# Norm and main first layer of the second half in two pieces, and the left-over keys' scores behind their tile's other chunks

### Which function is being tuned?

```python
x = x + attention(layernorm(x), ctx)       # x: 1024 x 128, ctx: 6404 x 96, 16 heads of 8
x = x + ffn(layernorm(x))
# attention: q = xWq + bq, k = cWk + bk, v = cWv + bv; softmax(q k^T / sqrt(8)) v, then Wo + bo
# ffn(x):
#   main   = gelu(x @ W1m + b1m) @ W2m + b2m                 # 128 -> 512 -> 128
#   logits = mean(x, over the 1024 rows) @ w_gate + b_gate   # 8 experts, top 2
#   out    = a * main + (1 - a) * sum of gate_w * expert(x)  # each 128 -> 512 -> 128
```

### Which lines change?

The second half's variance, square root, refinement, scaling, transposes, copy out of PSUM and main first layer are made for tiles 4 and 5 (256 queries), then for tiles 6 and 7. The scores of the left-over keys are issued last in their tile. Their product with the values, which was four products of 32 rows and 9 columns, is one of 128 rows and 128 columns (the values of the other heads in it are zeros).

```diff
                 act.wait_ge(table_step, 2)
                 act.activation(scratch[:, :], ones[0:1, 0:1], ACT.Sqrt).then_inc(table_step, 1)
-                act.wait_ge(var_ready, 3)
-                act.activation(rstd[:, 1, QT // 2:QT], rstd[:, 0, QT // 2:QT], ACT.Sqrt).then_inc(std_ready, 1)
+                for a in range(2):
+                    r = slice(QT // 2 + 2 * a, QT // 2 + 2 * a + 2)
+                    act.wait_ge(var_ready, 3 + a)
+                    act.activation(rstd[:, 1, r], rstd[:, 0, r], ACT.Sqrt).then_inc(std_ready, 1)
...
-                act.wait_ge(xnT_psum, 2 * NHALF)
-                act.activation(xnT[:, BANK:NQ], bank(4), ACT.Copy, accum_out=msum[:, 1:2]).then_inc(xnT_ready, 1)
+                for a in range(2):
+                    act.wait_ge(xnT_psum, 2 * NHALF + a)
+                    act.activation(xnT[:, BANK + a * PAIR:BANK + (a + 1) * PAIR], bank(4 + a, P, PAIR), ACT.Copy,
+                                   accum_out=msum[:, 1 + 2 * a:2 + 2 * a]).then_inc(xnT_ready, 1)
...
                     for t in range(r.start, r.stop):
                         last = v.bn_stats(stats[:, t, :], xres[:, t, :])
-                variance(halves[1], last, link)
+                    variance(range(r.start, r.stop), last, link)
...
-                refine(halves[1], 3, tlink)
-                scale_rows(halves[1])
-
-                dve.wait_ge(xnT_ready, 2 * NHALF)
-                v.tensor_tensor(msum[:, 2:3], msum[:, 0:1], msum[:, 1:2], ALU.add).then_inc(msum_ready, 1)
+                for a in range(2):
+                    tiles = range(halves[1].start + 2 * a, halves[1].start + 2 * a + 2)
+                    refine(tiles, 3 + a, tlink)
+                    scale_rows(tiles)
+
+                dve.wait_ge(xnT_ready, 2 * NHALF + 1)
+                v.scalar_tensor_tensor(msum[:, 2:3], msum[:, 0:1], msum[:, 1:2], msum[:, 3:4], ALU.add, ALU.add).then_inc(msum_ready, 1)
...
-                for m, (n, j) in enumerate(CHUNKS[CPT * t:CPT * t + CPT]):
+
+                for m, (n, j) in sorted(enumerate(CHUNKS[CPT * t:CPT * t + CPT]), key=lambda chunk: chunk[1][1] is None):
                     last = scores(ps[t % NSB][:, m * BANK:(m + 1) * BANK], *STEPS[n], j)
...
-                    for j in range(GH):
-                        r = slice(QUAD * j, QUAD * (j + 1))
-                        last = mm(dst[QUAD * j:QUAD * j + V9, :], vtail[r, PASSES[p][0], QUAD * j:QUAD * j + V9],
-                                  probs_of(tile)[r, m * BANK:(m + 1) * BANK],
-                                  start=first, stop=last_one, skip_group_check=True)
+
+                    last = mm(dst[:, :], vtail[:, PASSES[p][0], :], probs_of(tile)[:, m * BANK:(m + 1) * BANK],
+                              start=first, stop=last_one, skip_group_check=True)
...
+                def xn_transpose_piece(a):
+                    for i in range(2):
+                        t = QT // 2 + 2 * a + i
+                        pe.wait_ge(xn_ready, QT + t + 1)
+                        last = tr(bank(4 + a)[:, i * P:(i + 1) * P], xn[:, t, :], ident[:, :])
+                    last.then_inc(xnT_psum, 1)
+
+                def first_main_piece(a, blocks):
+
+                    for cb in blocks:
+                        last = mm(bank(cb, P, BANK)[:, a * PAIR:(a + 1) * PAIR], w1m_sb[:, cb * P:(cb + 1) * P],
+                                  xnT[:, BANK + a * PAIR:BANK + (a + 1) * PAIR], start=True, stop=True)
+                        if a == 1:
+                            last.then_inc(hid_psum, 1)
...
-                xn_transpose(1, bank(4))
+                xn_transpose_piece(0)
                 pe.wait_ge(xnT_ready, 2 * NHALF)
-                first_layer(0, range(CB, CB + 1))
+                first_main_piece(0, range(2))
+                xn_transpose_piece(1)
+                first_main_piece(0, range(2, CB))
+                pe.wait_ge(xnT_ready, 2 * NHALF + 1)
+                first_main_piece(1, range(1))
                 pe.wait_ge(msum_ready, 1)
                 mm(po[1][0:1, 0:E], msum[:, 2:3], wg[:, :], start=True, stop=True).then_inc(logit_psum, 1)
-                first_layer(0, range(CB + 1, CB * NHALF))
+                first_main_piece(1, range(1, CB))
```

More of the change, by code:

```diff
@@ L629, in variance @@
                 r = slice(tiles.start, tiles.stop)
-                if tiles.stop == QT:
+                if tiles.stop > QT // 2:
                     v.tensor_scalar(rstd[:, 0, r], mv[:, r, 1], EPS, 0.25, ALU.add, ALU.mult).then_inc(var_ready, 1)
```

### What did one profiled run look like?

How to read it: one execution, slowest core, us unless ns; L and a number is a source line. 1 busy time by engine, 2 the same in 40 slices (tenths; PEclk the granted TensorE clock), 3 DMA queues, 4 the chain that set the end, 5 groups by cost and what they waited for, 6 DMA issues and landing times.

```text
span 769.8 us, 13393 instructions
## 1 busy us (share of the span) xinstructions
PE 729.1 (95%) x5418; PEld 220.2 (29%) x5418; DVE 612.2 (80%) x858; ACT 718.2 (93%) x575; POOL 22.2 (3%) x48
## 2 busy tenths in 40 slices
PE   8999989999999999999999999999999999999898
PEld 5543222222222222222222222222222223222457
DVE  4963287899969997899889997999899986986320
ACT  5988999999999999999999999999999999999761
POOL 5031000000000000000000000000000000000000
PEclk9999999999999999999999999999999999999999
DMA  5678000111110000111100000111100000000021
GB/s 196 189 227 236 2 1 2 35 35 35 37 34 1 1 1 17 36 35 35 52 2 1 1 1 18 35 40 46 37 1 1 1 1 2 1 1 1 1 55 30
DMA packets 18044, 28.53 MB, mean 37 GB/s; under 512 B 5287, under 2 KB 8733, under 8 KB 17981
## 3 DMA queue, kind: packets, MB, share of 16 engines
q1 hardware_dynamic: 12730, 23.71, 10.5%
q0 software_dynamic: 4032, 3.30, 1.6%
q10 hardware_dynamic: 1218, 0.64, 0.3%
HBM read 19.50 MB, written 8.13 MB: 36 GB/s over the span
## 4 chain that ended last, share of the span: by engine, by line
PE 69%; ACT 17%; issue 14%; DVE 0%; POOL 0%; ACTq 0%; POOLq 0%; DVEq 0%
PE po L1335 35%; PE ps L1239 19%; ACT region_ctx L544 12%; ACT probs_own L544 4%; PE ps L1348 2%; PE po L1114 2%; PE ps L1104 1%; PE po L1358 1%; PE po L1321 1%; PE po L1239 1%; PE ps L1092 1%; PE po L1216 1%; PE po L1120 1%; PE po L1186 0%; PE ps L1358 0%
## 5 line engine op out<-in xcount | busy, mean ns | idle before, releaser
L544 ACT ACTIVATE region_ctx<-ps 128x1536 f32<-128x1536 f32 x372 | 523.7, 1497 | 10.2 <-PE ps L1239 8.9
L1335 PE MATMUL po<-region_ctx,v 128*9 128x512 f32 x2220 | 386.0, 595 | 0.3 <-ACT region_ctx L544 0.3
L1239 PE MATMUL ps<-qst,region_k 32*128 32x512 f32 x1480 | 249.1, 492 | 31.8 <-ACT region_ctx L544 22.5
L1239 PEld LDWEIGHTS ps<-qst,region_k 32*128 32x128 f32 x1480 | 95.7, 181 | 400.6 <-ACT region_ctx L544 278.1
L1335 PE MATMUL po<-probs_own,v 128*9 128x512 f32 x740 | 191.0, 595 | 0.0
L544 ACT ACTIVATE probs_own<-ps 128x1536 f32<-128x1536 f32 x124 | 185.6, 1497 | 2.3 <-PE ps L1239 2.2
L939 DVE TENSOR_SCALAR region_kT<-po 128x512 f32<-128x512 f32 x120 | 82.5, 687 | 44.1 <-PE po L1239 43.4
L942 DVE SCALAR_TENSOR_TENSOR region_kT<-region_kT,po 128x512 f32<-128x512 f32 x120 | 81.9, 682 | 0.3
L980 DVE SCALAR_TENSOR_TENSOR dres<-region_kT,dres 128x1024 f32<-128x1024 f32 x60 | 73.5, 1225 | 1.9
L977 DVE SCALAR_TENSOR_TENSOR dres<-region_kT,dres 128x1024 f32<-128x1024 f32 x60 | 73.2, 1220 | 0.2
L971 DVE SCALAR_TENSOR_TENSOR region_kT<-region_kT 128x1024 f32<-128x1024 f32 x60 | 73.2, 1220 | 0.0
(11 more groups left out here) (221 smaller groups left out, 338.9 us busy)
## 6 DMA issues: line engine op xcount, KB each, us to landing
region_k<-k_dram SPq DMA_DIRECT2D x40, 320.0 KB, 3.3
k_dram<-kparts SPq DMA_DIRECT2D x18, 320.0 KB, 3.7
qst<-q_dram POOLq DMA_DIRECT2D x12, 128.0 KB, 9.5
region_ctx<-in_ctx SPq DMA_DIRECT2D x2, 624.0 KB, 9.6
q_dram<-dres POOLq DMA_DIRECT2D x2, 512.0 KB, 3.6
k_dram<-kparts SPq DMA_DIRECT2D x2, 322.0 KB, 7.0
region_ctx<-in_ctx SPq DMA_DIRECT2D x1, 576.0 KB, 7.8
xres<-in_x SPq DMA_DIRECT2D x1, 512.0 KB, 4.4
```

Source lines behind the costliest of these rows:

```text
L544: act.activation(probs_of(t)[:, 0:cols], ps[t % NSB][:, 0:cols], ACT.Exp, scale=ESCALE).then_inc(exp_ready, 1)
L1239: return mm(dst, kst[r, kt * P:(kt + 1) * P], qst[r, g, queries], start=True, stop=True)
L1335: last = mm(dst[QUAD * j:QUAD * j + V9, :], w, src, start=first, stop=last_one, skip_group_check=True)
```

### How fast was the old version?

| | |
|---|---|
| median of three runs | 771.94 us |
| the profiled execution | 771.85 us |
| span of the profile | 769.8 us |
| TensorE (PE) busy | 729.1 us, 95% |
| ScalarE (ACT) busy | 718.2 us, 93% |
| VectorE (DVE) busy | 612.2 us, 80% |
| chain that ended last, by engine | PE 69%, ACT 17%, issue 14% |
| ScalarE waiting for scores (L1239), in all | 8.9 us in 15 waits, and 2.2 us in 5 |

### What did the forecast say?

ScalarE's exponentials were taken to set the pace up to 720 us, TensorE nearly level, then a chain from norm to second layer. Gains of 0.6 + 0.6 + 0.85 = 2.05 us, taken as 1.9, gave 770.0 us, range 769.2 to 771.4.

### Did it help?

New time over old: 0.9982, so close to no change.

The kernel takes 770.72 us (median of 14 runs, 770.21 to 771.87) where the kernel before takes 772.03 us in the same rounds (14 runs, 771.57 to 772.91). The ratio is 0.9982 with a 95% interval of 0.9975 to 0.9989: 1.3 us less. The profiled execution took 770.73 us with a span of 768.7 us, beside 769.8 us before.

What follows compares the result with a forecast made beforehand.

Steps and rivals of the forecast that it cites:

- three gains of 0.6, 0.6 and 0.85 us: Loop: left-over scores last, 0.6 us; loop: left-over values product made whole, 0.6; behind the loop: first layer ending earlier, 0.85.
- the order of the scores: Loop, three tiles (passes 0, 3, 5): left-over scores last saves TensorE 0.43 us each; ScalarE's waits, about 0.6 us, go.
- The step that failed: Loop, left-over values step: two records of 0.43 us replace eight taking 0.97; 0.1 us each over eight steps, 0.6 us.
- The norm and first layer in pieces: Behind the loop: TensorE starts on the first piece alone, so the first layer ends 0.85 us before the earlier 734.41.
- The mechanism: Behind the loop: TensorE needs only the first piece; 0.86 us of work on it covers the second's norm and copy.
- TensorE's work in between: First layer after the 729.75 us copy: 0.86 us, transposes, 0.86 us more, then piece 1 from 731.7 to 733.55.
- One link of the path: Behind the loop, before the first layer: two transposes to 729.2 us, then the first piece's half copy to 729.75.
- The later choice of experts: Logits 0.65 us later; expert weights land by 736.7 us, before the second layer's end at 737.1; nothing handed back.
- The strongest way to the other side: ScalarE still sets loop time, TensorE stalls for the second refine, expert weights come late: 772.3 us; chance of slower 0.05.

### Why was the prediction right in sign, and where its sum was wrong?

The prediction was 770.0 us, within 769.2 to 771.4, from three gains of 0.6, 0.6 and 0.85 us. The kernel takes 770.72 us beside 772.03, 1.3 us less: within the range, and smaller than forecast, because one of the three gains is a loss. That the total lies in the range owes something to luck: the order of the scores gave 1.27 us where 0.6 was forecast, which made good over half of what the product fell short (0.56 us lost where 0.6 was to be gained).

**The main cause of the gain** is the order of the left-over keys' scores. With it alone the kernel took 770.8 us beside 771.92, and its loop 1.27 us less. Where those scores stood in the middle of their tile, the tile's three chunks ran one after the other, 1.27 us in all; with them last, the other two, which use different rows of the array, run side by side, and the tile's scores take 0.86 us. This happens in three of eight passes, as was forecast. The prediction sized it at 0.6 us and was wrong: it said that ScalarE sets the loop's pace with 1.40 us a tile and counted only the idle time shown for ScalarE, 0.2 us a place, from one place. That place was the smallest: the waits fell by 0.40, 0.33 and 0.24 us. Nor does the idle time hold the whole cost: ScalarE without a wait starts an exponential every 1.34 us (two take 2.79 us, one 1.45), so that a wait that goes away also gives back 0.11 us of overlap. TensorE needs 1.40 us for a tile with a values step (scores 0.43, values 0.97). At these places TensorE sets the pace, and the exponentials came earlier by 0.41, 0.45 and 0.37 us, nearly TensorE's whole saving.

**The step that failed** is the product of the left-over keys with the values. The prediction took 0.86 us for the whole product, two records at the first layer's pace, instead of 0.97 for the four, and so a gain of 0.6 us. It takes 1.06 us: the exponentials fell back by 0.08 to 0.11 us behind each of seven places, the loop with this part alone was 0.56 us longer and the kernel took 772.45 us beside 771.92. The pace of the first layer was read where equal products follow one another and loads of weights run beside the product before. Here the step comes between products of another shape, and 0.20 us more is paid. That is about the length of its first load (0.19 us for 128 columns); that it is this load and nothing else in the change of shape is argued from the match and not shown. What is shown is that the shape in front counts: a second whole product right behind a first took 0.86 us, and with four products of 128 rows and 9 columns the step took 0.86 us behind an ordinary values step of that shape and 0.98 us behind scores. The kernel with these took 769.81 us beside 771.91, its loop 0.42 us less than with the 32-row products. The gain was there to be had, by another form.

**The norm and first layer in pieces** gained 0.54 us where 0.85 was forecast. The mechanism held: measured from the loop's end, the first layer began 0.78 us earlier than in the kernel before (at 729.01 + 0.60 = 729.61 us on the clock of the kernel before, where 729.75 was forecast and 730.39 was the time before), and the second piece's norm and copy were covered by work on the first. The term that was mis-sized is TensorE's work in between, 3.8 us in the forecast. It took 4.26 us, from 729.01 to 733.27: 0.26 us until the first records run at pace and 0.2 us before the second layer were left out of the sum. Both were there before too, in the 4.02 us from 730.39 to 734.41; new are the second piece's transposes, 0.22 us, which now stand in the middle. 0.78 - 0.24 = 0.54 us. One link of the path was not foreseen: the first piece's copy came right behind ScalarE's table load, which follows the second piece's square root, and not the transposes, which had ended less than 0.1 us before.

**The later choice of experts cost nothing**, as forecast. The first expert's weights were asked for at 733.24 us and landed 2.7 us later, at 735.9, and TensorE began with them at 736.84 without a gap. The strongest way to the other side that was named, weights that come too late, did not happen; nor did TensorE stall for the second piece, whose copy ended at 730.86 us and was first needed at about 731.7.

Run alone, the three parts gave 1.27 us less (the order), 0.56 more (the product) and 0.53 less (the pieces), 1.24 us less together; the medians of the changed kernel and the one before give 1.31, their spans 1.1. Beside the new order the product cost a little more than alone, 0.68 us of the loop.

### What carries over to other kernels?

Ask what stands in front of a small step before replacing it by fewer instructions: on TensorE a step of the same row and column tiles as the step in front took 0.86 us, one of other tiles more, and fewest instructions was the slowest form (1.06 us with two records, 0.97 with eight). Small products that use different rows belong side by side, with the one that needs all rows at the end. Where two engines are nearly level, don't price a saving by the idle time that the slower one shows: compare starts, since instructions that overlap when nothing holds them lose that overlap when they wait, and the idle time doesn't show it.

### What did the runs show of the hardware?

- A values step of eight f32 records took 0.86 us behind one of the same tiles (128 x 9), 0.98 us behind scores of 32 x 128, and 0.97 us behind 128 x 9 when only the rows of its own tiles differed (32 x 9). As one product of 128 x 128 (two records) it took 1.06 us behind either, and 0.86 us behind another like it. The loads alone last 87 to 91 ns (128 x 9), 82 to 87 (32 x 9) and 186 to 191 (128 x 128).
- The Trainium skill, page "TensorE: Matmul & The Clock Gate", section "LDWEIGHTS (loading the stationary operand)", says that the time of a load goes by the number of its columns and not its rows. The trace agrees on that: 0.18 us for 32 x 128 and 0.19 for 128 x 128. The section's formula gives an estimate of 107 ns for 128 columns, and here f32 loads took 187; the measurement decides.
- The same page, section "The mechanism", says that a load overlaps a running matmul only when its rows are others. The runs here differ: the 128-row, 9-column products of two steps in a row use the same rows and the second step took 0.86 us, with no load to be seen in it. The same section also has loads pulled ahead when they go to a background weight buffer; that would fit, and no run here tests it.
- Two exponentials of 128 x 1536 start 1.34 us apart where nothing holds them, though each is listed with 1.45 us.
